# State-space stage: the exponents one slot sooner and a new order of the stages on every engine

### What does this kernel compute?

```python
hbc = silu(conv(hidden_states @ in_proj_w))          # x, B, C; gate and dt beside them
decay = exp(where(i >= j, cum[i] - cum[j], -inf))
scores = einsum('bcihn,bcjhn->bcijh', C_c, B_c) * decay * dt_c
Y_diag = einsum('bcijh,bcjhp->bcihp', scores, x_c)
states = einsum('bclh,bclhn,bclhp->bchpn', exp(cum[-1] - cum) * dt_c, B_c, x_c)
state[c+1] = exp(cum[-1]) * state[c] + states[c]
Y_off = einsum('bclhn,bchpn,bclh->bclhp', C_c, prev_states, exp(cum))
hidden = (Y_diag + Y_off + D * x) * silu(gate)       # then RMS norm and @ out_proj_w
```

### What does the change do?

All lists of the stage get a new order. `cum_rows` and `differences` go from lag 2 to lag 1, the conv's SiLU of odd units from lag 1 to lag 2, `add_out` from 6 to 7, `add_squares` from 7 to 6. `transposes` moves up behind `y_off`, `differences` stands right ahead of `y_diag`, and `project_out` comes last; `clamp` and `decay` come near the head of ScalarE's slot and `scores` first in VectorE's.

```diff
--- before.py
+++ after.py
@@ -842,7 +842,7 @@
                                  ecum_d[bass.ds(2 * pair + i, 1), b * SEQ + P:(b + 1) * SEQ].broadcast_to([HD, SEQ - P]))\
                       .then_inc(er_in[r], 16)
 
-            pipeline(sp, (weights, -6), (out_weights, 0), (tables, 0), (cum_rows, 2), (exp_cum, 2))
+            pipeline(sp, (weights, -6), (out_weights, 0), (tables, 0), (cum_rows, 1), (exp_cum, 2))
             sp.wait_ge(early, 16)
 
         @block.tensor
@@ -931,8 +931,8 @@
                                          [wo_hi[:, e, :]], [wo_lo[:, e, :]], seeded=(e == 1 or c % 2 == 1), more=(e == 0))
                 last.then_inc(out_done, 1)
 
-            pipeline(pe, (project_x, 0), (y_off, 4), (project_gate, 0), (differences, 2), (states, 3), (transposes, 2),
-                     (project_out, 6), (y_diag, 3))
+            pipeline(pe, (project_x, 0), (y_off, 4), (transposes, 2), (project_gate, 0), (states, 3), (differences, 1),
+                     (y_diag, 3), (project_out, 6))
 
         @block.scalar
         def _(act):
@@ -996,8 +996,9 @@
                 wait(act, acc_done, n - 2)
                 act.activation(sq[:, j % 2, :], h[:, j % R, :], ACT.Square).then_inc(sq_done, 1)
 
-            pipeline(act, (out_weights_high, 0), (even(conv_silu), 2), (odd(gate), 1), (split_high, -1), (conv_first, 0), (odd(conv_silu), 1),
-                     (squares, 5), (h_high, 5), (even(gate), 0), (clamp, 2), (first_state, 3), (decay, 2))
+            pipeline(act, (out_weights_high, 0), (odd(conv_silu), 2), (clamp, 2), (decay, 2), (even(conv_silu), 2),
+                     (odd(gate), 1), (conv_first, 0), (squares, 5), (h_high, 5), (split_high, -1), (even(gate), 0),
+                     (first_state, 3))
 
         @block.vector
         def _(dve):
@@ -1081,8 +1082,8 @@
 
             for e in range(2):
                 dve.memset(own[RG * e:RG * e + 2, :, :].bitcast(F32), -1.0).then_inc(own_set, 1)
-            pipeline(dve, (split_low, -1), (off_term, 4), (out_weights_low, 0), (conv_taps, 0), (x_times_dt, 2), (recurrence, 3), (odd(add_out), 6),
-                     (direct_term, 3), (scores, 2))
+            pipeline(dve, (scores, 2), (odd(add_out), 7), (split_low, -1), (off_term, 4), (x_times_dt, 2),
+                     (out_weights_low, 0), (conv_taps, 0), (recurrence, 3), (direct_term, 3))
 
         @block.gpsimd
         def _(pool):
@@ -1132,7 +1133,7 @@
             pool.memset(out_acc[:, :, :], 0.0).then_inc(zeroed, 1)
             pool.memset(sq_acc[:, :, :], 0.0).then_inc(zeroed, 1)
             pool.wait_ge(zeroed, 2)
-            pipeline(pool, (x_to_state, 3), (add_squares, 7), (gated, 5), (add_terms, 4), (h_low, 5))
+            pipeline(pool, (add_squares, 6), (gated, 5), (x_to_state, 3), (add_terms, 4), (h_low, 5))
 
 
 def mamba_output_phase(nc, x_dram, gate_dram, out_acc, sq_acc, x, x1_dram):
```

### What did one profiled run look like?

The page is one execution under the profiler, slowest core; times in us unless marked ns, Lnnn a source line. Parts: engine busy times, 40 slices in busy tenths (PEclk is TensorE's granted clock), DMA queues, the critical chain, the costliest instruction groups (busy, mean ns, idle before and its releaser), DMA issues. The chain is left out here.

```text
span 1860.4 us, 40348 instructions
## 1 busy us (share of the span) xinstructions
PE 1648.2 (89%) x11431; PEld 1333.3 (72%) x11431; DVE 1369.4 (74%) x2953; ACT 1277.1 (69%) x2399; POOL 931.1 (50%) x935
## 2 busy tenths in 40 slices
PE   7999799999999999999999999934499989969990
PEld 6888588888888888888888888733366666648880
DVE  6574588888988888898888888845486775824435
ACT  6543588878888888888888888702286866836661
POOL 0000477676767776767777777720122323226662
PEclk9999899999999999999999999965699999979995
DMA  3571211111111111111111111041133242449737
GB/s 122 155 206 46 60 48 46 33 39 46 46 35 41 46 46 28 45 45 45 31 46 46 35 41 37 20 136 49 48 82 80 74 96 74 93 142 318 239 99 226
DMA packets 156844, 148.36 MB, mean 80 GB/s; under 512 B 54471, under 2 KB 139214, under 8 KB 156626
## 3 DMA queue, kind: packets, MB, share of 16 engines
q1 hardware_dynamic: 124338, 101.34, 20.4%
q10 hardware_dynamic: 24016, 26.67, 5.1%
q0 software_dynamic: 8400, 19.29, 2.9%
HBM read 90.79 MB, written 47.91 MB: 75 GB/s over the span
## 5 line engine op out<-in xcount | busy, mean ns | idle before, releaser
L1024 DVE SCALAR_TENSOR_TENSOR ssm_y<-ssm_px,ssm_prm,ssm_y 128x511 f32<-128x511 f32 (+2 forms) x384 | 286.2, 745 | 18.2 <-ACT ssm_y L950 9.1
L1102 POOL TENSOR_TENSOR ssm_t<-ssm_t 128x384 f32<-128x384 f32 x128 | 132.0, 1031 | 155.7 <-DVE ssm_t L1072 155.7
L950 ACT ACTIVATE ssm_y<-ssm_px,ssm_prm 128x512 f32<-128x512 f32 x128 | 99.5, 777 | 129.8 <-PE ssm_px L56 129.8
L1093 POOL TENSOR_TENSOR ssm_xw<-ssm_xdt,ssm_tab 128x384 f32<-128x384 f32 x128 | 106.1, 829 | 139.9 <-DVE ssm_xdt L1033 139.9
L1583 ACT ACTIVATE at_pe_<-at_sc,at_nm 128x128 f32<-128x128 f32 (+3 forms) x256 | 136.1, 545 | 49.7 <-DVE at_nm L1665 46.4
L1114 POOL TENSOR_TENSOR ssm_h_lo<-ssm_t,ssm_h_hi 128x512 fp32r<-128x512 f32 x128 | 163.2, 1275 | 11.9 <-ACT ssm_h_hi L991 10.5
L1108 POOL TENSOR_TENSOR ssm_t<-ssm_t,ssm_sg 128x512 f32<-128x512 f32 x128 | 165.6, 1294 | 0.0
L1120 POOL TENSOR_TENSOR sq_acc<-sq_acc,ssm_sq 128x512 f32<-128x512 f32 x128 | 164.1, 1282 | 0.1
L967 ACT ACTIVATE ssm_pd<-ssm_pd 128x1024 f32<-128x1024 f32 x128 | 129.8, 1014 | 43.4 <-PE ssm_pd L875 43.4
L54 PE MATMUL ssm_po<-ssm_wo_hi,ssm_h_hi 128*128 128x256 f32 x512 | 154.4, 302 | 4.9 <-POOL ssm_h_lo L1114 4.9
L1042 DVE TENSOR_TENSOR ssm_m_t<-ssm_pd,cb_m 128x1024 f32<-128x1024 f32 x128 | 155.9, 1218 | 2.1 <-ACT ssm_pd L971 2.1
(11 more groups left out here) (343 smaller groups left out, 4936.8 us busy)
## 6 DMA issues: line engine op xcount, KB each, us to landing
ssm_er<-ecum SPq DMA_DIRECT2D x256, 96.0 KB, 2.7
sorted<-blank ACTq DMA_DIRECT2D x1, 12730.0 KB
moe_xr<-sorted SPq DMA_DIRECT2D x23, 536.0 KB
at_stack<-at_split SPq DMA_DIRECT2D x192, 64.0 KB
first_raw<-in_w_xg SPq DMA_DIRECT2D x16, 512.0 KB, 3.7
moe_pl<-planes SPq DMA_DIRECT2D x32, 256.0 KB, 4.8
ssm_wo_raw<-in_w_out SPq DMA_DIRECT2D x16, 257.0 KB, 3.2
ssm_other<-cum_rows SPq DMA_DIRECT2D x256, 4.0 KB
```

The source lines that it names most:

```text
L1024: dve.scalar_tensor_tensor(y[:, j % 2, i:SEQ], px[:, 0:SEQ - i], prm[:, j, 3 - i:4 - i], y[:, j % 2, i:SEQ], ALU.mult, ALU.add).then_inc(t ...
L1102: pool.tensor_tensor(t2[:, j % R, P:SEQ], t2[:, j % R, P:SEQ], t1[:, j % 2, :], ALU.add).then_inc(hs_done, 1)
```

### What were the times without the change?

| | |
|---|---|
| median of 3 | 1856.49 us (1856.03 to 1857.24) |
| profiled execution: time, span | 1862.06 us, 1860.4 us |
| mean granted TensorE clock | 0.948 of full speed |
| busy: TensorE, VectorE, ScalarE, GpSimd | 1648.2, 1369.4, 1277.1, 931.1 us |
| exp on `pd` (L971), 128 of them | 130.7 us, 1021 ns each |
| scores (L1042), 128 of them | 155.9 us, 1218 ns each |
| conv taps (L1024), 384 of them | 286.2 us, 745 ns each |

### Faster or slower?

New time over old: 1.0533, so slower.

With the change the kernel takes 1956.57 us (median of 4 runs, 1955.48 to 1960.1); beside it the kernel before took 1856.87. The ratio is 1.0533, 95% interval 1.0516 to 1.0549: 99.7 us slower, where 15 us faster was forecast.

What follows compares the result with a forecast made beforehand. The prediction took TensorE to bound the state-space stage. From 1856.5 us it took off 25 for shorter seams and added 10 for the ScalarE chain and late off-diagonal term: 1841 us, range 1822 to 1862.

Steps and rivals of the forecast that it cites:

- TensorE sets the pace of this stage: State-space stage: TensorE is the limit, busy 298.63 of 300 us, with the other engines waiting for it.
- The new order on TensorE saves 0.2 us a slot: Seams between TensorE products: 0.09 where output meets diagonal, about 0.1 for one restart less; 25 us in all.
- Clamp, exponential, table load and SiLU ahead of the transposes: ScalarE chain in even slots: 4.4 us with handovers against about 4.6 us available on TensorE, so slack near zero.
- The sum, 15 us faster: Whole kernel: 1856.5 - 25 + 10 = 1841 us; chance 0.70 of being faster.
- I give back 0.15 us in each pair of units: State-space stage: cost of the tight ScalarE chain and VectorE's late off-diagonal term, 10 us in all.
- The strongest way to the other side: ScalarE chain and late off-diagonal term stop TensorE 0.7 us a pair against 0.4 saved: 1876 us; chance of slower 0.20.
- The unhidden weight load: TensorE after the diagonal product: the projection's weight load, 0.17 us idle, only moves to the output product.

### Why was the prediction wrong?

**TensorE sets the pace of this stage: right.** It was busy 298.63 of 300 us before, so whatever holds it up is paid in full, and that is what happened.

**The new order on TensorE saves 0.2 us a slot: right.** Forecast was 25 us, from keeping small products together and putting the output product directly ahead of the projection. The undisturbed slot went from 7.82 to 7.64 us, 0.18 saved, 23 us over 128 units. It was saved where it was expected: the product behind the last output matmul starts after 0.12 us where it took 0.21, and the second projection matmul starts 0.23 after the first where it took 0.34. With both stalls described below taken away the changed kernel took 1838.4 us against 1859.9, a gain of 21.5.

**Clamp, exponential, table load and SiLU ahead of the transposes have almost no slack and give back 10 us: wrong, they cost nothing measurable.** In the kernel with both stalls removed they stand in their new place and no matmul waits. In an ordinary even slot of the changed kernel SiLU ended at 628.7 us and the transposes started at 629.2 without waiting, so the slack was near half a microsecond.

**The sum, 15 us faster: wrong, because it reckoned only with stages that run in every slot.** The step that failed is "I give back 0.15 us in each pair of units", 10 us as the whole of the cost; the runs show 121 us, the 99.7 lost and the 21.5 that the rest of the change gains. Two stages that run once or twice in a turn of eight slots now stand at the head of an engine's list behind something late:

- The split of the output weights, first in ScalarE's list in one slot of eight, waits for the last output product. The change put that product last in TensorE's slot, and put clamp and exponential behind the split; before, the product ended about 1 us ahead of the slot's end, clamp and exponential were already done, and ScalarE waited 0.7 us. Now it waits 2.8 us and TensorE 2.9. With this wait alone taken away the kernel took 1886.6 us, 26.6 over before: 73 of the 121 us.
- The low part of the projection weights stands ahead of the off-diagonal term in VectorE's list, in two slots of eight. It needs the high part, which the change moved behind squares and `h_high` on ScalarE. VectorE is blocked for 2.0 us, the off-diagonal term comes late, and TensorE can't overwrite its PSUM tile with the states: 1.2 and 1.6 us in the traced turn. With this stage alone moved behind the conv taps the kernel took 1901.7 us, 41.8 over before: 58 of the 121 us. Moving only the high part behind squares and `h_high` in the kernel before cost 69.8 us.

These two are the main cause: with both taken away, 99.7 us of loss became 21.5 us of gain, near the 23 us that the slots' length gives, so nothing of size is left over. Their single values add up to 131, 10 more than the 121 of both together. The changed kernel has a fourth long slot of 9.2 us in five turns, in which TensorE waits for nothing. They are the clock's share of the second wait for the off-diagonal term in a turn (1.5 to 1.8 us), which ends just before: in the 8 us behind that wait the mean granted clock was 0.79 in these five turns and 1.00 in the ten others. With the weights' wait taken away there are three such slots, again the ones with 0.79, and with the low weights moved none. Why the clock falls in some turns only was not isolated.

**The strongest way to the other side was named with the wrong cause and a fifth of the size.** It had ScalarE's chain and the late off-diagonal term stop TensorE in each pair, 1876 us. TensorE does wait for exactly these two, but through the stages that run once or twice in a turn, three times in a turn, and with the clock behind it. The Trainium skill, in "PSUM — Partial Sum Buffer", section "Engine vs sequencer instructions", says that ScalarE's, VectorE's and GpSimd's queues are strictly first in, first out. The trace agrees: nothing behind the weights' split passed it in the 2.84 us that ScalarE idled.

**What the forecast had no term for is TensorE's clock.** In the kernel with the low weights moved behind the taps, the wait of 2.9 us lengthened its slot from 7.87 us to 10.84 in 5 turns and to 12.3 to 13.0 in 10. The difference is a granted clock that falls to 1.2 GHz for some microseconds after the stall; in the changed kernel it fell behind this wait in all 15 turns. Summed over slots (15 long ones against 10.84 us, five of 9.2 against 7.6) the clock makes about 30 of the 121 us, an estimate, and the waits the rest.

### What carries over to other kernels?

When the order of a software pipeline changes, go through the stages that run once in several slots first: look up what each waits for, where that now ends in the other engine's slot, and what stands behind it in the same list. A stage that waits for the end of another engine's slot must not stand ahead of that engine's next input, and two halves of one job (high part, low part) have to be moved together. A good average (here 0.18 us gained in each of 128 slots) is easily outweighed by three slots in eight.

### What did the runs show of the hardware?

- The cost of a stall on TensorE is not its length. In the 8 us behind a wait of 2.9 us the mean granted clock was 0.62 to 0.83 in all 15 turns of the changed kernel, but stayed at 1.00 in 5 of 15 when the low weights were moved behind the taps. Behind waits of 1.7 to 1.9 us (the copy moved in the kernel before) it was 0.79 in 13 of 15 turns, and those slots were 1.4 to 1.7 us longer than the other two. Behind waits of 1.5 to 1.8 us (the changed kernel) it was 0.79 in 5 of 15, and behind waits of 1.2 us it stayed at 1.00 each time. What decides between the two was not isolated.
- Two 512-column exponent matmuls on ten rows each, in different row groups, take 0.43 us to the next product (709.67 to 710.10), though each is listed with 0.50 us.
- The unhidden weight load moved with the diagonal product and did not grow: 0.17 us ahead of the projection before, 0.17 ahead of the output product after.
